# Rank comparison reads the scores from SBUF; one sigmoid pass fewer

## What was changed

ScalarE writes the scores to SBUF alone. The second sigmoid pass, which wrote the same scores over the logits in PSUM, is left out, and the comparison takes the scores (its first input) from the SBUF tile `score`, not from the PSUM tile `misc`. The second input, `order`, lies in SBUF as before.

```diff
             def scores(n):
                 act.wait_ge(logit_ps, n + 1)
-                for to in (score[:, :].rearrange("c (b n) -> c b n", b=2), rows):
-                    done = nc.scalar.activation(to, rows, ACT.Sigmoid, bias=vcol(V_BL))
-                done.then_inc(score_ready, 1)
+                nc.scalar.activation(score[:, :].rearrange("c (b n) -> c b n", b=2), rows, ACT.Sigmoid,
+                                     bias=vcol(V_BL)).then_inc(score_ready, 1)
...
                     done = nc.vector.scalar_tensor_tensor(
-                        out=beaten[0:p, g, :].rearrange("p (b n) -> p b n", b=2), in0=misc[0:p, :, 0:NH], scalar=OWN[0:p, g:g + 1],
-                        in1=order[0:p, at:at + NP].rearrange("p (b n) -> p b n", b=2), op0=ALU.subtract, op1=ALU.is_gt,
+                        out=beaten[0:p, g, :], in0=score[0:p, :], scalar=OWN[0:p, g:g + 1],
+                        in1=order[0:p, at:at + NP], op0=ALU.subtract, op1=ALU.is_gt,
                         accum_out=rank[0:p, g:g + 1])
```

## What the kernel has to compute

```python
pooled = x_pad.reshape(b, c, gh, p, gw, p).mean(axis=(3, 5))        # 24 x 24 = 576 patches
r1 = silu(bn(conv2d(pooled, rw1), rg1, rb1))
scores = sigmoid(conv2d(r1, rw2) + rbias2).reshape(b, num_patches)
top_vals, top_idx = top_k(scores, k)                                 # k = 144
...
y = silu(bn(conv2d(pixel_unshuffle(sel, 2), ew1), eg1, eb1))
y = silu(bn(conv2d(y, dww, groups=HIDDEN, pad=1), dwg, dwb))
refined = pixel_shuffle(bn(conv2d(y, ew2), eg2, eb2), 2) * top_vals  # put back at top_idx, zero elsewhere
```

## The kernel as it stood

| what | before |
|---|---|
| time, median of 3 | 267.68 us |
| the profiled execution: time, span | 267.56 us, 265.5 us |
| granted TensorE clock | 0.994 |
| busy PE, DVE, ACT, POOL | 229.2, 196.1, 156.2, 147.2 us |
| second sigmoid pass, misc<-misc, 128x576 (L375, ACT) | 8 x 707 ns |
| comparison, 128x576 (L507, DVE) | 32 x 816 ns, 8 x 809 ns for the 64-row block |
| POOL adds of a run of two pieces (L293, L295, L297, L299) | 3468, 1833, 829, 509 ns each |
| POOL adds of a run of one piece (the same lines) | 1818, 1028, 538, 374 ns each |

### Profiler output for the unedited kernel

One profiled execution on the slowest core, in us unless ns is written; L12 is line 12 of the kernel. 1 busy time (PEld: TensorE's weight loads), 2 busy tenths in 40 slices (PEclk: granted clock), 3 DMA queues, 4 the chain that ended last, 5 costly groups with the idle time before them and its releaser, 6 DMA issues.

```text
span 265.5 us, 4388 instructions
## 1 busy us (share of the span) xinstructions
PE 229.2 (86%) x1400; PEld 126.1 (48%) x1400; DVE 196.1 (74%) x352; ACT 156.2 (59%) x210; POOL 147.2 (55%) x132
## 2 busy tenths in 40 slices
PE   0099787998989898998989998998899999999980
PEld 0033443544636545544636663654545664665540
DVE  3977989399766979399766977498847965796570
ACT  2866994786449753886449744986358934431200
POOL 0049999995199906995299918993499200000000
PEclk9999999999999999999999999999999999999997
DMA  7999999939797679959899999941550555055589
GB/s 264 427 425 431 424 422 426 423 125 362 281 395 302 241 319 375 355 224 359 287 377 366 279 298 389 405 180 59 237 237 0 237 237 237 0 237 237 237 230 244
DMA packets 23580, 76.93 MB, mean 290 GB/s; under 512 B 17296, under 2 KB 17296, under 8 KB 18320
## 3 DMA queue, kind: packets, MB, share of 16 engines
q1 hardware_dynamic: 23568, 76.79, 76.3%
HBM read 39.03 MB, written 37.75 MB: 289 GB/s over the span
## 4 chain that ended last, share of the span: by engine, by line
POOL 46%; PE 24%; issue 17%; DMA 6%; DVE 2%; SPq 1%; POOLq 1%; ACT 0%; DVEq 0%
POOL sum L293 23%; POOL sum L295 13%; PE hid L705 8%; PE pairs L736 7%; POOL sum L297 6%; DMA x<-in_x 6%; PE hid L718 4%; PE pairs L733 3%; POOL pooled L299 3%; SPq L244 1%; DVE x L543 1%; POOL rstd L307 1%; DVE w_img L490 1%; PE misc L680 1%; PE misc L673 1%
## 5 line engine op out<-in xcount | busy, mean ns | idle before, releaser
L543 DVE TENSOR_TENSOR x<-pairs,x 128x768 f32<-128x768 f32 x96 | 89.2, 952 | 35.2 <-PE pairs L736 35.2
L360 ACT ACTIVATE junk<-x,neg_first 128x1536 uint8<-128x1536 f32 x48 | 75.0, 1565 | 8.1 <-DVE neg_first L463 8.1
L736 PE MATMUL pairs<-h_s,w 64*128 64x384 f32 x384 | 77.6, 482 | 0.0
L293 POOL TENSOR_TENSOR sum<-x 128x768 f32<-128x768 f32 (+1 forms) x28 | 70.7, 2525 | 0.2 <-DMA x<-in_x 0.2
L705 PE MATMUL hid<-x,w_img 128*64 128x384 f32 x384 | 70.7, 508 | 0.0
L733 PE MATMUL pairs<-coef_p,b 64*128 64x384 f32 x192 | 48.0, 496 | 2.3 <-DVE x L543 1.8
L705 PEld LDWEIGHTS hid<-x,w_img 128*64 128x64 f32 x384 | 25.3, 134 | 37.2 <-issue 37.0
L295 POOL TENSOR_TENSOR sum<-sum 128x384 f32<-128x384 f32 (+1 forms) x28 | 38.4, 1373 | 2.2
L718 PE MATMUL hid<-h,taps 128*128 128x192 f32 x192 | 38.9, 344 | 0.4 <-issue 0.4
L718 PEld LDWEIGHTS hid<-h,taps 128*128 128x128 f32 x192 | 31.7, 188 | 9.6 <-issue 9.6
L736 PEld LDWEIGHTS pairs<-h_s,w 64*128 64x128 f32 x384 | 33.9, 187 | 4.6
(11 more groups left out here) (63 smaller groups left out, 176.6 us busy)
## 6 DMA issues: line engine op xcount, KB each, us to landing
x<-in_x SPq DMA_DIRECT2D x21, 1536.0 KB, 10.2
out_x<-x SPq DMA_DIRECT2D x20, 1536.0 KB, 6.0
out_x<-x SPq DMA_DIRECT2D x8, 768.0 KB, 5.1
x<-in_x SPq DMA_DIRECT2D x6, 768.0 KB, 7.9
x<-in_wide SPq DMA_DIRECT2D x1, 768.0 KB, 13.1
small<-in_small SPq DMA_DIRECT2D x1, 488.0 KB, 11.8
```

Of the source, the lines that this page charges most:

```text
L293: nc.gpsimd.tensor_tensor(s4, v[:, :, 0:2, :], v[:, :, 2:4, :], ALU.add).then_inc(pool_step, 1)
L360: nc.scalar.activation(junk[:, p % 2, :], X[n_slot][:, p * PC_PIX:(p + 1) * PC_PIX], ACT.Square, bias=neg_first[:, :], accum_out=squares[: ...
L543: nc.vector.tensor_tensor(v, o, v, ALU.add).then_inc(evac, 1)
L736: done = nc.tensor.matmul(pairs[:, j % 2, i, 0:CH_N], w2[half, j, :], h2_s[half, r, :], start=False, stop=True)
```

## Expected

PE was taken to set the loop's pace, delayed by late comparisons. 6 x 4.5 us for loop images plus 4 us for the head made 31 us, less about 1 us for ACT: 297 us, range 284 to 304.

## Measured

Slower: a run takes 12.9% more time than it did.

| what | before | after |
|---|---|---|
| time, median of 6 runs | 267.69 us | 302.66 us (300.44 to 303.43) |
| ratio, with its 95% interval | | 1.1293 (1.1257 to 1.1329) |
| the profiled execution: time, span | 267.56, 265.5 us | 303.43, 301.3 us |
| granted TensorE clock | 0.994 | 0.948 |
| busy PE, DVE, ACT, POOL | 229.2, 196.1, 156.2, 147.2 us | 243.8, 222.9, 152.1, 159.8 us |

The kernel became 35.0 us slower. ACT lost its 8 passes, and PE, DVE and POOL became busier with the same work.

The account below looks back on a forecast made before the run.

Parts of the forecast that it names:

- PE sets the pace: In the loop PE's instructions stand nearly back to back; its wait for the choice is 3.8 us in all.
- what delays the last comparison delays PE: In the loop, any delay of the last comparison on DVE was to reach PE through the choice, image after image.
- DVE and POOL take turns: In the ranking, comparisons with both inputs in SBUF and POOL's adds alternate; one such DVE instruction took 1.71 us, not 0.82.
- For one image: In a loop image, comparisons wait for adds of 3.48 and 1.83 us, evacuation is some 3 us late, choice about 4.5.
- Six images of the loop pay, and the head 4 us: Six loop images lose 4.5 us each, POOL being idle for the last; five head comparisons meeting short adds lose about 4.
- 31 us in all: Whole kernel: 6 x 4.5 us for loop images plus 4 us for the head, before about 1 us off for ACT.
- The shorter ACT chain: On ACT, dropping a 0.71 us pass starts the second activation about 0.4 us earlier per image, about 1 us in all.
- The other way: Ranking in the loop: comparisons do not block, the choice comes 0.4 us or more earlier, 264.5 us; faster given 3%.

## Afterwards

### Why the prediction came out as it did

Main cause: the comparison now takes both of its tensors from SBUF, and such a DVE instruction and a POOL add that reads SBUF shut each other out for a whole instruction. A comparison took 816 ns before and 1738 ns after on average, 0.82 us still where POOL was idle; with POOL's adds of the loop cut to a few columns the same change cost 4.2 us, not 35.0. The move of the comparison by itself gave 302.88 us. The Trainium skill, SBUF — State Buffer, "Who interferes with whom", states that a DVE instruction with two SBUF inputs contends with a GpSimd instruction that reads SBUF, and that the order of issue decides who blocks. The trace agrees: the comparison that started inside a 3.47 us add took 3.15 us, and the add that started inside a comparison took 2.23 us, not 1.83.

Point by point:

- *PE sets the pace, and what delays the last comparison delays PE.* Right for the change: PE's wait for the choice rose from 3.8 to 16.5 us. But the pace before was not PE's alone: with POOL's adds of the loop cut to a few columns the kernel before took 253.20 us, 14.3 us less.
- *DVE and POOL take turns, read off one DVE instruction with both tensors in SBUF that met a POOL add in the head and took 1.71 us, not 0.82.* Right, and it was the step that gave the sign and most of the size.
- *For one image: the first comparison waits out the long POOL add, the add to x behind the second comes 3 us late, the choice 4.5 us late.* Right in kind, too large in size for that image (the third). There the choice came 10.70 us after the start of the conv1 ahead of it, before the change 7.00 us after: 3.7 us more. The estimate left out that `chosen`, the last step on DVE, would be shorter: it now took 0.35 us, where before it had taken 1.85 us beside a POOL add. In the fourth image, where `chosen` had taken 0.17 us before, the same measure gives 4.6 us more.
- *Six images of the loop pay, and the head 4 us.* Five images paid in full, 5.4 us each on average with the slower clock behind the wait; the sixth paid 3.3 us, since nothing was left to pool when its last comparisons ran. The head paid 4.8 us, but that the forecast came near is luck: its choice was only 2.7 us later, and the rest was conv1 at half clock (5.39 us, not 2.95).
- *31 us in all, as the sum of delays.* Here a term was missing. After the longer waits PE was granted half its clock (0.50 for 6.7 us behind the choice of the third image, the longest stretch of the loop), and its matmuls took 14.6 us more. With the waits filled by matmuls that nothing reads the kernel took 293.98 us: 8.7 us of the loss came back with the clock. One of the fills stood where PE had nothing to wait for and cost about 1.3 us, so the clock's share is some 10 us (an estimate) and the waiting some 25. The waiting was forecast about 6 us too large and the clock at nothing; the two misses partly cancelled, and 302.66 us lay near the top of the range. That it lay in the range at all is in part luck.
- *The shorter ACT chain gives at most 0.4 us per image, about 1 us in all.* Wrong both ways. Left out alone, with the comparison still on PSUM, the pass gave 5.8 us (261.67 us), since the ranking then ends ahead of the POOL add that `chosen` had met. Together with the move it gave nothing (302.66 with it left out, 302.88 with it kept): the comparison ends when the add ends, however early it starts.
- *The other way: 264.5 us if the comparisons do not block.* It did not come, and the gain was put too small (3.2 us): with the pass left out and the comparisons still on PSUM, where they do not block, the kernel took 261.67 us, 5.8 us less than before.

### What to carry to other kernels

A copy in PSUM that looks superfluous can be worth its pass on ScalarE, because it keeps a DVE instruction at one SBUF input while GpSimd works. Before such a copy is removed, look at what POOL runs in the same stretch, and in the trace for one instruction of the new kind that already meets it. Split a change into its halves: here one half alone was worth 5.8 us, and the other hid that. And where PE is made to wait, ask what the wait does to its clock; the matmuls behind it are part of the price.

### What the hardware showed that was not expected

- In the kernel before, a DVE instruction on 128x5 elements (the choice of the patches) took 1.85 us when it started together with a POOL add of 1.83 us, and 0.17 us at the shortest; the scaling of the weights (128x384) took 1.83 us at the median, and 0.41 us with POOL's adds of the loop cut to a few columns. Beside POOL the size of such an instruction says little of its price. With the adds cut the kernel before took 253.20 us, so POOL cost it 14.3 us already.
- Behind waits of PE of 0.3, 1.2 and 2.5 us, with matmuls between them, the granted clock fell to 0.50 (1.2 of 2.4 GHz), for 6.7 us in one image and 3 to 4 us in four others; in the kernel before, whose wait for the choice was at most 0.7 us in the loop, it was 1.00 in that stretch. The clock cost at least a quarter of the loss: filling the waits brought back 8.7 of 35.0 us.
- The time that an engine is shut out stands in neither its idle time nor in any list of waits: DVE's busy time rose by 26.8 us and POOL's by 12.6 us with the same work.
